# Expert tiles of two 128-row halves with an expert each, with the bias folded into the weights and the tile loops unrolled

## The edit

A tile still has 256 slots, but experts are padded to 128, and each half of a tile has its own expert: a run has 20 tiles. The W1 products are done for each half separately, 24 of 128 columns instead of 12 of 256. The last feature of a normalized row (minus the sum of the others) is replaced by 1, so that the last row of the folded W1 holds the first bias; one Gelu without bias covers the whole tile. ScalarE makes the high half of the result, VectorE the low half. The tile loops are written out in full. GpSimd's arithmetic on whole arrays moves: collecting to VectorE (for the first group of a block inside the second group's tile steps), `ln_b` to VectorE, `w2_b` to a product on TensorE, the scan's matrices to ScalarE. The weights come already turned from the host, and the host's arrays are loaded as they are.

```diff
-PEELED = RING - 1
-ROUNDS = -(-(2 * TOKENS // TILE + EXPERTS - 1 - PEELED) // RING)
-TILES = PEELED + ROUNDS * RING
+TILES = -(-(2 * TOKENS // SUB + EXPERTS - 1) // 2)
...
+        def sub_experts(eng, r, i):
+
+            word = eng.value_load(owners[0:1, r % GROUPS, i // WORD_TILES:i // WORD_TILES + 1])
+            return [(word >> (DIGIT * k)) & (EXPERTS - 1) for k in range(WORD_SUBS)]
...
+            for i in range(TILES):
+                if i % WORD_TILES == 0:
+                    owned += sub_experts(eng, r, i)
+                n = r * TILES + i
+                before = (tile_at(n - LAG), owned[2 * (i - LAG):2 * (i - LAG) + 2]) if i >= LAG else None
+                step(i, tile_at(n), owned[2 * i:2 * i + 2], before)
...
-            def collect(r):
-
-                g = r % GROUPS
-                wait_gathered(pool, g, r // GROUPS + 1)
-                pool.wait_ge(shares_ready, r + 1)
-                rows = [P, STEPS, D]
-                for k in range(2):
-                    ins = nc.gpsimd.tensor_tensor(stage[:, g, k], stage[:, g, k],
-                                                  share[:, g, k, :].unsqueeze(2).to_broadcast(rows), ALU.mult)
-                settle(ins)
-                settle(nc.gpsimd.tensor_tensor(xn[:, g], xn[:, g], stage[:, g, 0], ALU.add))
-                nc.gpsimd.tensor_tensor(xn[:, g], xn[:, g], stage[:, g, 1], ALU.add).then_inc(collected, 1)
...
-            def add_to_rows(g, bias, signal):
-
-                nc.gpsimd.tensor_tensor(resid[:, g], resid[:, g],
-                                        bias[:, :].unsqueeze(1).to_broadcast([P, STEPS, D]), ALU.add)\
-                    .then_inc(signal, 1)
...
-            act.dma_start(w1_stage, W1.rearrange("e (c f) d -> f (e c) d", f=P)).then_inc(ffn_in, 16)
-            act.dma_start(w2_stage, W2.rearrange("e h f -> h e f")).then_inc(ffn_in, 16)
+            act.dma_start(w1_in[0:P - 1, :], W1T_in[0:P - 1, :]).then_inc(ffn_in, 16)
+            act.dma_start(w1_in[P - 1:P, :], b1_row).then_inc(ffn_in, 16)
+            for h in range(2):
+                act.dma_start(last_row[h], W1T_in[P - 1:P, h * W_HALF:(h + 1) * W_HALF].to_broadcast([P, W_HALF]))\
+                    .then_inc(ffn_in, 16)
+            act.dma_start(w2_in, W2T_in).then_inc(ffn_in, 16)
...
-                for c2 in range(2):
-                    if not early(tile):
-                        act.wait_ge(h_ready, n * 2 + (c2 - 3))
-                    for c in (2 * c2, 2 * c2 + 1):
-                        ins = nc.scalar.activation(hid[:, half, c, :], z_ps[half][:, c, :], ACT.Gelu,
-                                                   bias=b1T[:, bass.ds(e * FC + c, 1)], scale=INV1)
-                    ins.then_inc(gelu_done, 1)
+                if n >= 2:
+                    act.wait_ge(h_ready, n - 1)
+                nc.scalar.activation(hid[:, half], z_ps[half][:, :, :], ACT.Gelu, scale=INV1).then_inc(gelu_done, 1)
+                if n >= RING:
+                    act.wait_ge(y_ready, n + 1 - RING)
+                act.wait_ge(gelu_done, n + 1)
+                nc.scalar.activation(hid_hi[tile.slot], hid[:, half], ACT.Copy, scale=SH).then_inc(hi_ready, 1)
...
+            def ssm_matrices():
+
+                act.wait_ge(folded, 1)
+                act.wait_ge(ssm_back, 16 * 3 * CHUNK)
+                for dst, src in ((T, mT[:, :, :]), (U, mU[:, :, :]), (V, mV[:, :, 0:CHUNK])):
+                    by_channel = dst[:, :, :].rearrange("p g (t c) -> p g t c", c=CPG)
+                    for c in range(CPG):
+                        nc.scalar.activation(by_channel[:, :, :, c], src, ACT.Copy, scale=same_c[:, c:c + 1])
...
-                for c in range(FC):
-                    z = z_ps[half][:, c, :]
+                for s, e in enumerate(experts):
+                    at = slice(s * SUB, (s + 1) * SUB)
+                    x_hi, x_lo = tile_x[tile.slot][:, 0, at], tile_x[tile.slot][:, 1, at]
+                    for c in range(FC):
+                        z = z_ps[half][:, c, at]
...
+                nc.vector.memset(halves[:, g, :, D - 1:D], 1.0)
+                nc.vector.memset(halves[:, g, :, 2 * D - 1:2 * D], 0.0).then_inc(halves_ready, 1)
...
+            def split_hidden(tile):
+
+                n, half = tile.n, tile.half
+                dve.wait_ge(hi_ready, n + 1)
+                nc.vector.scalar_tensor_tensor(hid_lo[tile.slot], hid[:, half], SH, hid_hi[tile.slot],
+                                               ALU.mult, ALU.subtract).then_inc(h_ready, 1)
...
+                    if r % GROUPS == 0 and 2 <= i < 2 + GROUPS * QUADS:
+                        add_half_b(*divmod(i - 2, QUADS))
+                    if r % GROUPS == 1 and i >= COLLECT_FROM:
+                        quad, k = divmod(i - COLLECT_FROM, 3)
+                        if quad < QUADS and k < 2:
+                            collect_pick(r - 1, quad, k)
...
+            COLLECT_FROM = 6
```

More of the change, by code:

```diff
@@ L40 @@
 FC = HIDDEN // P
-TILE = 2 * P
+SUB = P
+TILE = 2 * SUB
 RING = 4
-PEELED = RING - 1
-ROUNDS = -(-(2 * TOKENS // TILE + EXPERTS - 1 - PEELED) // RING)
-TILES = PEELED + ROUNDS * RING
 LAG = 2
 DIGIT = 3
-OWNER_PAD = RING + LAG - PEELED
-assert EXPERTS == 2 ** DIGIT and DIGIT * (RING + LAG) <= 24
+TILES = -(-(2 * TOKENS // SUB + EXPERTS - 1) // 2)
+WORD_SUBS = 8
+WORD_TILES = WORD_SUBS // 2
+WORDS = TILES // WORD_TILES
+assert EXPERTS == 2 ** DIGIT and DIGIT * WORD_SUBS <= 24 and WORDS * WORD_TILES == TILES
 SLOTS = TILES * TILE
@@ L63, with tile_at, build @@
 Tile = namedtuple("Tile", "n half half_laps slot slot_laps")
[L66 to L74, removed]
+def tile_at(n):
+    return Tile(n=n, half=n % 2, half_laps=n // 2, slot=n % RING, slot_laps=n // RING)
 HALVES = [slice(0, STEPS // 2), slice(STEPS // 2, STEPS)]
-def build(nc, x, w1_w, w1_b, v1_w, v1_b, w2_w, w2_b, conv_w, A, B_ssm, C_ssm, D_ssm,
-          Wr, br, W1, b1, W2, b2, ln_w, ln_b, out):
+VEC_CONV, VEC_W1B, VEC_V1B, VEC_LNW, VEC_LNB, VEC_B2, VECS = 0, 3, 4, 5, 6, 7, 7 + EXPERTS
+def build(nc, x, projections, w2b_row, ssm_rows, same_channel, WrT_in, br, W1T_in, b1_row, W2T_in, vectors, out):
     ctx = ExitStack()
@@ L171, in build @@
         routed = hid[:, :, :, :].rearrange("p a b c -> p (a b c)").rearrange("p (j n) -> p j n", n=P)
[L173 to L183, removed]
+        tap_terms = states[:, 1:1 + CHUNK * STATES].rearrange("p (a b) -> p a b", a=CHUNK)
+        w1_in = stage[:, 0].rearrange("p k j d -> p (k j d)")
+        w2_in = stage[:, 1].rearrange("p k j d -> p (k j d)")
+        last_row = [a[:, :, :].rearrange("p a b -> p (a b)") for a in (T, U)]
+        W_HALF = EXPERTS * HIDDEN // 2
         st = sb("st", [P, STEPS, 6])
@@ L278, in turned_units @@
             return [("xnT", r, k) for k in range(QUADS)]
-        aux = [("small", 0), ("small", 1)] + turned_units(0) + [("logits", 0), ("ranks", 0)]
+        aux = turned_units(0) + [("logits", 0), ("ranks", 0)]
         aux += turned_units(1) + [("logits", 1), ("ranks", 1)]
-        aux += [("W1T", k) for k in range(EXPERTS)] + [("W2T", k) for k in range(EXPERTS)]
         def mixer_units(g, *kinds):
@@ L376, in last_tiles @@
[L376 to L381, removed]
-        block = ctx.enter_context(nc.Block())
[L384 to L390, removed]
+            owned = []
@@ new lines, in run_tiles @@
+            for i in range(TILES):
[4 more added lines that the diff above has]
+                step(i, tile_at(n), owned[2 * i:2 * i + 2], before)
+            return [(tile_at(r * TILES + i), owned[2 * i:2 * i + 2]) for i in range(TILES - LAG, TILES)]
+        SMALL_LOADS, REST_LOADS = 2, 4
+        WEIGHT_PARTS = 8
@@ L395, in _, with zero_slots @@
             sp.dma_start(resid[:, 0], token_rows(x_rows, 0)).then_inc(x_in[0], 16)
[L396 to L400, removed]
+            sp.dma_start(WrT[:, :], WrT_in).then_inc(small_in, 16)
+            sp.dma_start(br_bc[:, :], br.to_broadcast([P, EXPERTS])).then_inc(small_in, 16)
+            sp.dma_start(ssm_in[:, :], ssm_rows).then_inc(ssm_in_ready, 16)
+            sp.dma_start(same_c[:, :], same_channel).then_inc(ssm_in_ready, 16)
             for g in range(1, GROUPS):
                 sp.dma_start(resid[:, g], token_rows(x_rows, g)).then_inc(x_in[g], 16)
[L403 to L416, removed]
+            def zero_slots(g):
                 sp.dma_start(slot_x[g].rearrange("(p a) d -> p a d", p=P),
@@ L434, in _, with load_tile, store_tile @@
                     .then_inc(ssm_back, 16)
[L436 to L439, removed]
+            for g in range(1, GROUPS):
+                zero_slots(g)
+            sp.dma_start(projT[:, 3:5, :], projections[:, 1:3, :]).then_inc(rest_in, 16)
+            sp.dma_start(w1T[:, :], projections[:, 0, :]).then_inc(rest_in, 16)
+            sp.dma_start(w2b_at0[:, :], w2b_row).then_inc(rest_in, 16)
+            sp.dma_start(vec[:, :, :], vectors.to_broadcast([P, VECS, D])).then_inc(rest_in, 16)
+            def load_tile(r, i):
```

(168 more changed lines are left out.)

310 lines of the change are left out of this document (116 added, 194 removed).

## What the kernel has to compute

```python
# expert block, on xn = layernorm(x); two of eight experts per token
topk_vals, topk_idx = top_k(xn @ Wr.T + br, 2)
topk_w = softmax(topk_vals)
for e in range(8):
    cw = sum(topk_w * (topk_idx == e), axis=-1)
    y = gelu(xn @ W1[e].T + b1[e]) @ W2[e].T + b2[e]      # 128 -> 512 -> 128
    out = out + cw[:, None] * y
z = layernorm(out + xn) * ln_w + ln_b

x = x + 0.5 * expert_block(layernorm(x))
x = x + mixer(layernorm(x))
x = x + 0.5 * expert_block(layernorm(x))
```

## Where the time went without the edit

| | before |
|---|---|
| time, median of 3 runs | 679.6 us (676.54 to 680.43) |
| span of the profiled execution | 676.9 us |
| busy: PE (matmul) | 415.8 us, 61% |
| busy: DVE (VectorE) | 541.1 us, 80% |
| busy: ACT (ScalarE) | 263.7 us, 39% |
| busy: POOL (GpSimd) | 358.6 us, 53% |
| longest low-half split (L1220) on the chain | 4.87 us |
| ScalarE's queue issuing the weights' load (from 11.19 us) | 8.00 us |

### One profiled run, no edit

One profiled execution on the slowest core, in us unless ns is written; L12 is line 12 of the kernel. 1 busy time (PEld: TensorE's weight loads), 2 busy tenths in 40 slices (PEclk: granted clock), 3 DMA queues, 4 the chain that ended last, 5 costly groups with the idle time before them and its releaser, 6 DMA issues.

```text
span 676.9 us, 15031 instructions
## 1 busy us (share of the span) xinstructions
PE 415.8 (61%) x4207; PEld 373.7 (55%) x4208; DVE 541.1 (80%) x1232; ACT 263.7 (39%) x550; POOL 358.6 (53%) x326
## 2 busy tenths in 40 slices
PE   0560518993789966419395977438959899672000
PEld 0560517882678855418385977427848688552000
DVE  5579726999979999992789686749999799999366
ACT  0460326661456633231154331316636566523000
POOL 2047577759127783077522017867750277843770
PEclk9999677997799986857787989659979999957555
DMA  8963123530235522111000001134513365311321
GB/s 253 368 206 69 34 70 106 136 105 16 62 94 130 140 58 54 40 50 51 24 1 0 1 5 53 46 85 116 138 46 92 92 141 140 78 31 53 107 81 39
DMA packets 107235, 57.77 MB, mean 85 GB/s; under 512 B 63512, under 2 KB 100288, under 8 KB 106816
## 3 DMA queue, kind: packets, MB, share of 16 engines
q1 hardware_dynamic: 96928, 36.35, 20.3%
q0 software_dynamic: 8192, 16.79, 8.9%
q10 hardware_dynamic: 2080, 4.19, 1.7%
HBM read 16.38 MB, written 28.87 MB: 67 GB/s over the span
## 4 chain that ended last, share of the span: by engine, by line
PE 28%; issue 22%; DVE 21%; POOL 17%; ACT 4%; DMA 3%; ACTq 2%; DVEq 2%; SPq 0%; POOLq 0%
POOL stage L549 9%; POOL slot_x L533 7%; DVE turned L1217 6%; PE z_ps L860 4%; PE y_ps L878 4%; PE y_ps L880 4%; PE z_ps L862 4%; PE z_ps L861 4%; PE y_ps L882 3%; DVE tile_y L1230 3%; DVE st L1043 2%; DVE split_buf L1217 2%; ACT hid L736 2%; ACT xn L704 1%; PE z_ps L814 1%
## 5 line engine op out<-in xcount | busy, mean ns | idle before, releaser
L736 ACT ACTIVATE hid<-z_ps,b1T,scales 128x256 f32<-128x256 f32 x368 | 177.9, 563 | 149.0 <-PE z_ps L862 75.8
L549 POOL DMA_INDIRECT stage<-slot_y,slots x128 | 133.6, 1044 | 143.7 <-issue 83.5
L533 POOL DMA_INDIRECT slot_x<-halves,slots x128 | 133.9, 1046 | 71.7 <-issue 38.7
L1220 DVE SCALAR_TENSOR_TENSOR turned<-hid,scales,turned 128x512 f16<-128x512 f32 x92 | 103.7, 1128 | 3.3
L878 PE MATMUL y_ps<-W2T,turned 128*128 x368 | 71.1, 229 | 47.7 <-DVE turned L1220 25.0
L1217 DVE TENSOR_SCALAR turned<-hid,scales 128x512 f16<-128x512 f32 x92 | 69.7, 757 | 13.8 <-ACT hid L736 11.9
L1220 DVE SCALAR_TENSOR_TENSOR split_buf<-hid,scales,split_buf 128x512 f16<-128x512 f32 x92 | 69.1, 751 | 3.3
L882 PE MATMUL y_ps<-W2T,turned 128*128 x368 | 70.0, 229 | 0.0
L880 PE MATMUL y_ps<-W2T,turned 128*128 x368 | 69.9, 229 | 0.0
L878 PE MATMUL y_ps<-W2T,split_buf 128*128 x368 | 66.7, 222 | 2.0 <-DVE tile_y L1230 1.9
L878 PEld LDWEIGHTS y_ps<-W2T,turned 128*128 128x128 f16 x368 | 37.7, 102 | 53.7 <-issue 52.0
(11 more groups left out here) (235 smaller groups left out, 1059.0 us busy)
## 6 DMA issues: line engine op xcount, KB each, us to landing
slot_y<-tile_y SPq DMA_DIRECT2D x92, 128.0 KB
slot_x<-tile_y SPq DMA_DIRECT2D x2, 2944.0 KB, 28.8
resid<-in_x SPq DMA_DIRECT2D x2, 1024.0 KB, 5.3
stage<-in_W ACTq DMA_DIRECT2D x1, 2048.0 KB, 19.2
slot_x<-halves,slots POOLq DMA_INDIRECT x128, 2.2
stage<-slot_y,slots POOLq DMA_INDIRECT x128, 2.5
out_x<-resid SPq DMA_DIRECT2D x1, 1024.0 KB, 4.8
out_x<-resid SPq DMA_DIRECT2D x2, 512.0 KB, 2.6
```

Source lines behind the costliest of these rows:

```text
L533: pool.indirect_dma_start(out=slot_x[g], in_=halves[:, g, j, :], in_offset=None, out_offset=bass.IndirectOffsetOnAxis(ap=slots[:, g, k, j: ...
L549: pool.indirect_dma_start(out=stage[:, g, k, j, :], out_offset=None, in_=slot_y[g], in_offset=bass.IndirectOffsetOnAxis(ap=slots[:, g, k, ...
L736: ins = nc.scalar.activation(hid[:, half, c, :], z_ps[half][:, c, :], ACT.Gelu, bias=b1T[:, bass.ds(e * FC + c, 1)], scale=INV1)
L1220: nc.vector.scalar_tensor_tensor(hid_lo[tile.slot][:, at, :], hid[:, half, at, :], SH, hid_hi[tile.slot][:, at, :], ALU.mult, ALU.subtract)\
```

## On the chip

Slower: a run takes 14.9% more time than it did.

| | before | after |
|---|---|---|
| time, median | 680.0 us (676.54 to 680.43, 4 runs) | 779.9 us (777.1 to 782.89, 4 runs) |
| span of the profiled execution | 676.9 us | 776.0 us |
| first Gelu of the first stretch of tiles | 105.6 us | 171.4 us |
| last store of the first stretch | 282.9 us | 353.9 us |
| first Gelu of the second stretch | 455.2 us | 530.5 us |

The ratio is 1.149 (95% interval 1.146 to 1.153): the kernel became 15% slower. The differences of the two spans by stage, from the table: 65.8 us in the start, 5.2 in the first stretch (182.5 against 177.3), 4.3 in the mixer and what surrounds it (176.6 against 172.3), 24.1 in the second stretch (183.1 against 159.0), nothing in the end (62.4 against 62.6). A stretch is counted here from its first Gelu to its last store, which is a few microseconds less than in the earlier trace rows, where it begins with the first tile's load.

A forecast was written before the change was run, and what follows sets the result against it. TensorE was to bound the tiles at about 2.6 us each: 94 us saved in two stretches, 10 at the start, about 2 in the mixer, so the profiled 677 becomes 571 and the chip's 680 becomes 572 us, range 538 to 615.

The forecast's parts named there:

- the mixer and what surrounds it: Mixer between the two stretches: loses GpSimd's help and also its disturbance; about 2 us saved.
- the two stretches of tiles: Expert tiles: each stretch becomes some 119 us instead of 166.5, 47 saved, twice, 94 us together.
- TensorE keeps about 2.6 us a tile: TensorE in the expert tiles: 24 first products of 128 columns replace 12 of 256, still about 2.6 us a tile.
- 10 saved: Start: 8.0 us of issuing the weight load and turning weights go, ScalarE builds scan matrices before its tiles; 10 us saved.
- The rival that was given 4 in 100: Expert tiles: TensorE's sequencer takes 4.8 us a tile, 384 us against 340, time near 705; chance of slower 0.04.
- 12 us saved elsewhere: Outside the stretches: 10 us saved at the start and about 2 in the mixer.
- VectorE's and ScalarE's loads: Expert tiles: estimated 2.0 us a tile for VectorE and 2.1 for ScalarE with one Gelu.
- 119 forecast: Each stretch: 106 us for 40 tiles, 4 of filling, about 9 of stall; some 119 us instead of 166.5.
- 9 forecast: Second run's tiles: VectorE collects group 0; eight gathers take 10 us against three tiles' 8; about 9 us of stall.

## Afterwards

### Why the prediction was wrong

The prediction was 572 us, range 538 to 615; 779.9 was measured. Two large terms of its sum came out with the wrong sign: the two stretches of tiles, forecast 94 us shorter, were 29.3 longer, and the start, forecast 10 shorter, was 65.8 longer. So did a small one, the mixer and what surrounds it: 2 us shorter was forecast, 4.3 longer measured, and no run takes that apart.

**The step that failed first: "TensorE keeps about 2.6 us a tile."** It priced only the products themselves, 48 of 55 ns, and took that for the engine's time. Shown instead: 4.6 us a tile, at the full clock of 2.4 GHz. The main cause of the measured outcome is that each half of a tile has an expert of its own, so that TensorE needs a new pair of weight addresses for every three products (about 0.165 us at 55 ns each) and no longer for every 0.32 us or more of them. Its sequencer works each address out by register instructions. A pair with its three products takes 0.22 to 0.25 us, sixteen pairs a tile, with a gap besides where an expert begins; so the addresses set the pace. Two runs show it from both sides. With one expert for both halves of a tile, all else but the order of the products as in the change, a tile took 2.68 us and the kernel 657.3 us, 122.7 less. With two experts a tile put into the kernel before, all else as before, a tile took 4.02 us and the kernel 747.3 us; with the same halves but one expert, 687.7. So the written-out loops aren't the cause, and the 128-column products cost 9.5 us at most. There are 13% fewer tiles (80 for 92), but each takes 4.6 us, where the kernel before, slowed by VectorE and at a mean granted clock of 0.89 and 0.92 of full speed, still made one in 3.9 us in its first stretch and 3.5 in its second (177.3 and 159.0 us over 46). A register instruction lasts 32 to 46 ns in the trace, and what follows it starts 60 to 97 ns after its start. What of the rest is handling, and what is a wait for its result, the runs don't separate.

**The second: "10 saved" at the start.** The first Gelu came 65.8 us later, not 10 earlier. The prediction saw that ScalarE's queue would no longer spend 8.0 us on issuing the weights, and didn't ask how the new loads are spread over the DMA engines. The change loads W1 as 127 rows, since the last one is replaced by the bias; that went as 127 packets of 16 KB one after another, 77.6 us, with ScalarE's queue and the zeros, which must be in the slots before GpSimd's first scatter, stuck behind. With the load cut into 112 and 15 rows the kernel took 708.2 us, 71.7 less, and the first Gelu came at 98.4 us: 7.2 earlier than in the kernel before, near the 10 that were forecast.

**The rival that was given 4 in 100.** The prediction named TensorE's sequencer, with 96 product and load instructions and doubled address arithmetic a tile, as the strongest way to the other side: 4.8 us a tile and a time near 705, with 4 in 100 for a slower kernel. It was the address arithmetic of these: 36 register instructions a tile instead of 23. The tile took 4.6, and with the load cut in two the time was 708.2. The mechanism was right and its price nearly; the chance was far too small. That the times agree so closely is in part luck. The rival's sum sets 384 us against 340, a figure that nothing in its rows gives (two stretches of 166.5 us, as it counted them, are 333), and with its own 12 us saved elsewhere ends at 709; measured with the load cut, the two stretches were 29.7 us longer, the start 7.2 shorter, the mixer 6.4 longer. The trace before gave no reason for so small a chance: there the products are issued without gaps while each pair of addresses has 0.32 us or more of products, which says nothing of 0.165.

**What held.** VectorE's and ScalarE's loads were near the estimates (1.29 us for a low half and 0.34 for each half's result, 2.0 in sum as forecast; 1.11 and 1.15 us for a Gelu and a high half, 2.3 in sum against 2.1). The low-half split takes 1285 ns for a whole tile in both buffers, where half a tile took 751 ns in one and 1128 in the other; that GpSimd's whole-array arithmetic had made the difference fits, but no run moved it alone. With both faults taken away (the load cut in two, one expert for both halves of a tile) the stretches took 122 and 120 us, for 119 forecast, VectorE waited 8.6 us for the gathers in the second, for 9 forecast, and the kernel took 581.4 us, 9.4 above the prediction. By stage, the stretches were 94 us shorter than before, as forecast, the start 4.6 shorter and not 10, the mixer 2 longer and not 2 shorter. In the sum itself 40 tiles at 2.6 us are 104 and not 106; at the 2.68 measured they are 107. That kernel gives the second halves another expert's results; it measures costs and isn't a way to do the change.

### What to carry to other kernels

Before a tile is cut into smaller pieces with data-dependent operands, count the register instructions per product as well as the products: here some 85 to 89 ns each once they set the pace, against 55 ns for a product of 128 columns. An engine that issues without gaps shows only that its address work fits under the present products per address. And look at the row count of each new load: 127 rows in one load, instead of 112 and 15 in two, delayed a whole kernel by 72 us, and a transfer issued earlier on another queue was late with it.

### What was not expected of the hardware

- A load of 127 rows of 16 KB moved at 27 GB/s (16,384 bytes in 611 ns), where with 112 and 15 rows all of the weights' packets had started by 30.5 us; the slots' zeros, from another engine's queue, landed 108.3 us after their issue because of it, and 33.6 us after it with the load cut.
- In the same written-out program, with the same products in another order but 18 register instructions less a tile, TensorE went from 4.6 to 2.68 us a tile. The granted clock was at full speed in the slower one all the time (1.00 in its first stretch), and the busy share hardly tells either: PE is busy in 92% of the slow kernel's first stretch and in 90% of the fast one's.
- In the rolled loop with one expert the compiled program kept the addresses of the first half for the second, so that 48 more products per four tiles came with no register instruction more (91 in both, 2099 in each trace) and cost 9.5 us.
